# A Perceiver layer in one program: attention begun on half of the keys and queries, norms, gates and the token choice formed anew

## The chip, the core and the metric

The kernel runs on one core of a Trainium2 chip. A core has five engines that run their own instruction queues strictly in order and meet through semaphores: TensorE (matrix products, PE in the profile), VectorE (DVE), ScalarE (ACT), GpSimd (POOL) and SyncE (SP, which here only issues transfers). The metric is the device time of one execution in microseconds, the median of the runs. One execution is also profiled.

## The reference, cut to what matters

`x` is (4, 128, 128): four batches of 128 tokens of 128 features. Three residual blocks follow each other, each on a layer norm of `x`:

```python
# 1: attention, 16 heads of 64, keys and values from ctx (4, 2048, 128), causal
scores = einsum('bhqd,bhkd->bhqk', q, k) * SCALE + (1 - mask) * -10000.0
out = einsum('bhqk,bhkd->bhqd', softmax(scores), v) ... @ w_o
# 2: linear attention with gates
V = x;  K = exp(linear(x, Wk1, bk1))
S = cumsum(K * V, axis=1) / (cumsum(K, axis=1) + 1e-06)
Q = sigmoid(linear(x, Wq1, bq1));  O_ar = S * Q
E = concat([0, V[:, 1:] - O_ar[:, :-1]]);  K2 = sigmoid(0.02 * linear(shifted x, Wk2, bk2) / sqrt(D))
O_ma = cumsum(K2 * E, axis=1) * leaky(Q) shifted
return linear(O_ar + O_ma, Wproj, bproj)
# 3: eight experts; each expert picks its T/8 = 64 likeliest tokens
probs = softmax(xt @ Wg);  _, top_idx = top_k(probs.T, cap)
tok2exp = assigned ? argmax over the experts that picked the token : argmax over all
out = sum over e of gate[e] * (gelu(xt @ W1[e]) @ W2[e])
```

Only the first 128 keys can be seen by 128 queries, so the kernel uses these alone, after it has shown from norms of the weights and of the whole context that no masked score could matter (the guard; where that fails, a general path runs, which these inputs don't enter).

## The kernel before, in words

All is float32 but the masks. The first block projects keys, queries and values: eight products each of 128 x 512 (a chunk `c` of the 1024 inner features against four batches; two heads per chunk). Scores come in eight sets of eight heads: set `u` is batch `u // 2`, half `u % 2` of the heads, and fills two PSUM banks with four heads each. Each bank is a unit: `row_max` on VectorE, four exponentials on ScalarE (`exps`), `row_sum` on VectorE, `scale` on GpSimd, `turn_probs` on TensorE, the copy back (`turned`) on VectorE or ScalarE. `weigh_values(u)` multiplies with the values, `heads_out` copies the result and `post_out(b)` (L975) projects a batch back.

The second block goes batch by batch: `post_x1`, statistics, a norm (three GpSimd steps L428 to L432, then VectorE or ScalarE), `post_turn2`, three gate products (`post_gates`, L989), on ScalarE `K`, `tq` and `tk` (a sigmoid is formed as half a tanh plus a half), then products on GpSimd (L444 to L471), cumulative sums on VectorE (L1400, L1405), a reciprocal (L1409), K2O (L1414), the scan S2 (L1420), Oma (L1426), and `post_proj` on TensorE. The third block: the second norm, logits, `hidden(k)` and `answer(k)` (16 half-steps of each kind; one is two experts of a batch in four products), the router's softmax, 8 rounds of the eight largest on VectorE (`top_round`, L1466, L1469), the choice among ties (`choose`), the gates. For batches 0, 1 and half of 2 the gates become diagonal matrices (`diagonal`) and TensorE adds the experts (`combine`, L1069); the rest VectorE adds (`add_answer`, L1556).

Every engine has its own list of calls in `common`, written out by hand: the order of these lists is the order of the work. A helper such as `take(bank, reader, count)` makes TensorE wait until the last reader of a PSUM bank is through. In the diagonals, `ident` is scaled by a column of `gate`.

## Time and profile before

| | us |
|---|---|
| median of 3 runs (116.09 to 116.9) | 116.16 |
| the profiled execution | 116.39 |
| its span, first to last instruction | 114.6 |
| TensorE busy | 105.1 |
| VectorE, ScalarE, GpSimd busy | 80.6, 72.2, 59.1 |

The profiled execution's own time is 1.8 us more than its span. TensorE's granted clock is at its full level through the whole span but the last slice. TensorE's busy time includes the modelled tail of each product, which overlaps the next one, so the distance between two starts tells more than a duration. An engine's idle time costs something only where another engine waits behind it.

### The profile page before, as it was taken

How to read it: one execution, taken by the hardware profiler on the slowest of the kernel's cores; microseconds unless marked ns; L12 is line 12 of the kernel's file. 1: busy time of each engine (PE TensorE's matmuls, PEld its weight loads, DVE VectorE, ACT ScalarE, POOL GpSimd, SP SyncE). 2: the span in 40 equal slices, each digit the busy share in tenths (PEclk: the TensorE clock that was granted, in tenths of full speed). 3: DMA queues.
4: the chain of work that ended last, by engine and by line, in shares of the span. 5: the costliest groups of instructions: out<-in, count | busy, mean ns of one | idle time of the engine just before them, and what ended most of it. 6: DMA issues, size and time to landing. Idle time of an engine off the chain costs nothing.

```text
span 114.6 us, 2476 instructions
## 1 busy us (share of the span) xinstructions
PE 105.1 (92%) x839; PEld 82.5 (72%) x839; DVE 80.6 (70%) x222; ACT 72.2 (63%) x177; POOL 59.1 (52%) x122
## 2 busy tenths in 40 slices
PE   5999999999899999999899985899999999999930
PEld 2663443855686576978688875799899999988930
DVE  0079859698998967975777676879433499878730
ACT  4022559899999968796963246996479655228500
POOL 7028991045571990369798988888610000006900
PEclk9999999999999999999999999999999999999996
DMA  3899999791000000000000000000000000000012
GB/s 93 315 410 423 423 435 367 283 410 74 0 3 9 3 0 0 0 6 0 0 0 0 6 0 0 0 0 6 0 0 0 6 6 0 0 0 6 6 47 59
DMA packets 3281, 9.72 MB, mean 85 GB/s; under 512 B 576, under 2 KB 1728, under 8 KB 2496
## 3 DMA queue, kind: packets, MB, share of 16 engines
q1 hardware_dynamic: 2976, 9.25, 20.5%
q10 hardware_dynamic: 288, 0.26, 0.8%
q8 instruction: 9, 0.15, 0.5%
q14 instruction: 8, 0.07, 0.2%
HBM read 9.25 MB, written 0.26 MB: 83 GB/s over the span
## 4 chain that ended last, share of the span: by engine, by line
PE 35%; DVE 18%; POOL 17%; ACT 14%; issue 6%; DMA 4%; SPq 1%; POOLq 0%; DVEq 0%; ACTq 0%
ACT probs L603 6%; PE turn_ps L1047 4%; DMA x_sb<-in_x 4%; PE score_ps L932 4%; PE turn_ps L943 4%; PE head_ps L954 4%; PE score_ps L1029 4%; PE misc_ps L975 3%; DVE won L1466 3%; DVE work L1469 3%; PE score_ps L1069 3%; PE misc_ps L866 3%; DVE wsum L1251 2%; POOL rstd L430 2%; POOL causal_b L403 2%
## 5 line engine op out<-in xcount | busy, mean ns | idle before, releaser
L491 POOL TENSOR_TENSOR probs<-probs,rinv 128x512 f32<-128x512 f32 x16 | 16.3, 1039 | 11.8 <-DVE rinv L1357 11.8
L603 ACT ACTIVATE probs<-score_ps,negmax 128x128 f32<-128x128 f32 x64 | 17.8, 408 | 1.9 <-PE turn_ps L943 1.1
L1029 PE MATMUL score_ps<-xfT,w_sb 128*128 128x128 f32 x128 | 16.6, 277 | 0.1
L1029 PEld LDWEIGHTS score_ps<-xfT,w_sb 128*128 128x128 f32 x128 | 15.3, 192 | 0.4 <-ACT probs L673 0.3
L497 POOL TENSOR_SCALAR ctx_sb<-ident,gate 128x128 f32<-128x128 f32 x8 | 4.7, 607 | 20.5 <-DVE gate L1546 20.5
L673 ACT ACTIVATE probs<-score_ps 128x512 f32<-128x512 f32 x16 | 9.2, 593 | 8.3 <-PE score_ps L1029 8.3
L1344 DVE TENSOR_REDUCE negmax<-score_ps 128x4 f32<-128x512 f32 x16 | 10.3, 680 | 1.3 <-PE score_ps L932 1.3
L1355 DVE TENSOR_REDUCE rsum<-probs 128x4 f32<-128x512 f32 x16 | 10.7, 666 | 0.0
L943 PE MATMUL turn_ps<-ident,probs 128*128 128x128 f32 x64 | 9.2, 278 | 0.4 <-ACT probsT L611 0.3
L943 PEld LDWEIGHTS turn_ps<-ident,probs 128*128 128x128 f32 x64 | 7.0, 141 | 2.8 <-issue 1.8
L954 PE MATMUL head_ps<-probsT,v_sb 128*64 128x128 f32 x128 | 8.8, 279 | 0.0
L932 PE MATMUL score_ps<-kT_sb,qT_sb 64*128 64x128 f32 x128 | 8.5, 272 | 0.0
L578 ACT ACTIVATE sq_sb<-ctx_sb 128x1024 f32<-128x1024 f32 x8 | 8.4, 1056 | 0.0
L932 PEld LDWEIGHTS score_ps<-kT_sb,qT_sb 64*128 64x128 f32 x128 | 7.8, 188 | 0.9
L1047 PE MATMUL turn_ps<-w_sb,probs 128*128 128x128 f32 x64 | 8.5, 278 | 0.0
L1047 PE MATMUL score_ps<-w_sb,probs 128*128 128x128 f32 x64 | 8.4, 277 | 0.0
L1243 DVE BATCH_NORM_STATS2 stats<-x_sb 128x6 f32<-128x128 f32 x12 | 3.2, 290 | 6.7 <-DMA x_sb<-in_x 6.4
L1047 PEld LDWEIGHTS turn_ps<-w_sb,probs 128*128 128x128 f32 x64 | 7.8, 192 | 0.0
L954 PEld LDWEIGHTS head_ps<-probsT,v_sb 128*64 128x64 f32 x128 | 6.9, 136 | 1.2 <-issue 0.9
L1047 PEld LDWEIGHTS score_ps<-w_sb,probs 128*128 128x128 f32 x64 | 7.7, 192 | 0.0
L1351 DVE COPY probsT<-turn_ps 128x512 f32<-128x512 f32 x7 | 4.8, 692 | 3.6 <-PE head_ps L954 2.8
L858 PE MATMUL score_ps<-xnT_sb,wq_sb 128*128 128x512 f32 x16 | 7.1, 597 | 0.0
(191 smaller groups left out, 226.9 us busy)
## 6 DMA issues: line engine op xcount, KB each, us to landing
ctx_sb<-in_ctx SPq DMA_DIRECT2D x4, 1024.0 KB, 10.9
w_sb<-in_w SPq DMA_DIRECT2D x2, 1024.0 KB, 18.1
wq_sb<-in_w_q SPq DMA_DIRECT2D x1, 512.0 KB, 5.7
wv_sb<-in_w_v SPq DMA_DIRECT2D x1, 512.0 KB, 10.5
wo_sb<-in_w_o SPq DMA_DIRECT2D x1, 512.0 KB, 14.7
ctxk_sb<-in_ctx_k ACTq DMA_DIRECT2D x2, 128.0 KB, 2.9
wk_sb<-in_w_k SPq DMA_DIRECT2D x2, 128.0 KB, 3.0
x_sb<-in_x SPq DMA_DIRECT2D x1, 256.0 KB, 4.7
```

The lines of the kernel that those rows point to most:

```text
L491: nc.gpsimd.tensor_tensor(probs[:, i % PB], probs[:, i % PB], rinv[:, i, :].unsqueeze(2).to_broadcast([P, 4, T]), ALU.mult).then_inc(scale ...
L578: nc.scalar.activation(sq_sb[:], ctx_sb[:, c], ACT.Square, accum_out=ksum[:, c:c + 1]).then_inc(ctx_squared, 1)
L603: a = nc.scalar.activation(probs[:, i % PB, j, :], score_ps[i % 4][:, j * T:(j + 1) * T], ACT.Exp, bias=negmax[:, i, j:j + 1])
L673: nc.scalar.activation(gelu_sb[:, k % 4].rearrange("p a b -> p (a b)"), score_ps[k % 2][:], ACT.Gelu).then_inc(gelu_done, 1)
L858: nc.tensor.matmul(proj_bank(PROJ_Q + c), wq_sb[:, c * P:(c + 1) * P], xnT_sb[:].rearrange("p b k -> p (b k)"), start=True, stop=True).the ...
L932: m = nc.tensor.matmul(score_ps[(2 * u + par) % 4][:, j * T:(j + 1) * T], qT_sb[r, 4 * hf + j, b * T:(b + 1) * T], kT_sb[r, 4 * hf + j, b ...
L943: t = nc.tensor.transpose(turn_ps[i % 2][:, j * T:(j + 1) * T], probs[:, i % PB, j, :], ident[:])
L954: m = nc.tensor.matmul(head_ps[par * HD:(par + 1) * HD, j * T:(j + 1) * T], v_sb[:, b, 8 * hf + 2 * j + par, :], probsT[:, par, j, :], sta ...
L1029: mm = nc.tensor.matmul(score_ps[k % 2][:, (2 * e2 + f) * T:(2 * e2 + f + 1) * T], w1_sb[:, 2 * ep + e2, f * P:(f + 1) * P], xfT[:, b, :], ...
L1047: mm = nc.tensor.matmul(out_ps(b, e // 4)[:, e % 4 * D:(e % 4 + 1) * D], gelu_sb[:, k % 4, 2 * e2 + f, :], w2_sb[:, e, f, :], start=(f == ...
L1344: nc.vector.tensor_reduce(negmax[:, i, :], four(score_ps[i % 4][:]), AX_X, ALU.max, negate=True).then_inc(maxes, 1)
L1355: nc.vector.tensor_reduce(rsum[:, i, :], probs[:, i % PB], AX_X, ALU.add).then_inc(sums, 1)
```

## The change: what it does

**Order of attention.** Sets are numbered by `UNIT_OF` (batch, half): (0,0), (1,0), (0,1), (1,1), (2,0), (2,1), (3,0), (3,1). Set 0 and 1 need only chunks 0 to 3 of keys and queries. Six query products stand ahead of set 0; the last two, and the values, stand between sets. Keys 6, 7 and queries 4 to 7 go to two other PSUM banks. The copy of the turned `x` goes from VectorE to ScalarE. `w_v` is loaded ahead of the context. The squares of the weights get room in `gate_room`, so the exponentials don't wait for their sums any more; one of the two sums (`weight_norms(0)`) moves to the second block.

**Norms.** GpSimd only forms the power; epsilon is added on VectorE, and every norm of the second and third block is applied on VectorE.

**Second block.** `Q` and `K2` aren't formed as such: `post_weighted` and `post_oar` on VectorE take (tq + 1) and 0.5 into products, K2O is formed from `Oar`.

**Choice of tokens.** The least chosen probability of each expert is spread by TensorE over 128 partitions (`spread_least`), marks are made in the layout of `prob_sb` (`mark`), the rank among ties is counted by products with triangular and all-ones matrices (`rank_ties`).

**End.** ScalarE makes three of the diagonals of batch 1; the output goes out as two transfers, batches 2 and 3 from ScalarE's queue.

```diff
+    UNIT_OF = ((0, 0), (1, 0), (0, 1), (1, 1), (2, 0), (2, 1), (3, 0), (3, 1))
...
-        wsq_sb = probs[:, 0:4].rearrange("p a b c -> p (a b c)").rearrange("p (w h d) -> p w h d", w=2, h=H)
+        gate_room = sb("gate_room", [P, 4, B, T])
+        K_sb, KV_sb, Kc_sb, KVc_sb = (gate_room[:, n] for n in range(4))
+        wsq_sb = gate_room[:].rearrange("p a b c -> p (a b c)").rearrange("p (w h d) -> p w h d", w=2, h=H)
...
+        PROJ_DVE = ("k2", "k4", "k6", "k7", "q1", "q2", "q4", "q6", "v1", "v5", "v6",)
+        PROJ_ACT = ("k1", "k0", "k3", "k5", "q0", "q3", "q5", "q7", "v0", "v2", "v3", "v4", "v7",)
...
-        TURN_DVE = (1, 3, 4, 6, 9, 13, 14)
+        TURN_DVE = (2, 5, 4, 6, 8, 10, 15)
...
-            load_ctx(0)
-            load_ctx(1)
             sp.dma_start(wv_sb[:], w_v).then_inc(ld_wv, 16)
-            load_ctx(2)
-            load_ctx(3)
+            for n in range(GUARD_LOADS):
+                load_ctx(n)
...
-            def norm_factors(b, m, var, r, sh, mv_done, var_done, rstd_done, shift_done):
-
-                pool.wait_ge(mv_done, since(mv_done) + b + 1)
-                nc.gpsimd.tensor_scalar(var[:, b:b + 1], m[:, b, 1:2], EPS_LN, None, ALU.add).then_inc(var_done, 1)
+            def norm_factors(b, m, r, var_done, rstd_done):
+
                 pool.wait_ge(var_done, since(var_done) + b + 1)
-                nc.gpsimd.tensor_tensor(r[:, b:b + 1], var[:, b:b + 1], minus_half[:, 0:1], ALU.pow).then_inc(rstd_done, 1)
-                pool.wait_ge(rstd_done, since(rstd_done) + b + 1)
-                nc.gpsimd.tensor_scalar(sh[:, b:b + 1], m[:, b, 0:1], r[:, b:b + 1], -1.0, ALU.mult, ALU.mult).then_inc(shift_done, 1)
+                nc.gpsimd.tensor_tensor(r[:, b:b + 1], m[:, b, 1:2], minus_half[:, 0:1], ALU.pow).then_inc(rstd_done, 1)
...
-            def gate_levels(b):
...
-                nc.gpsimd.tensor_scalar(Q_sb[:, b], tq_sb[:, b], 0.5, 0.5, ALU.mult, ALU.add).then_inc(Q_done, 1)
...
-                nc.gpsimd.tensor_tensor(QK2_sb[:, b], Q_sb[:, b], K2_sb[:, b], ALU.mult).then_inc(QK2_done, 1)
...
-                nc.gpsimd.tensor_tensor(SQK2_sb[:, b], KVc_sb[:, b], QK2_sb[:, b], ALU.mult).then_inc(SQK2_done, 1)
...
-                nc.gpsimd.tensor_tensor(Oar_sb[:, b], SQ_sb[:, b], Kc_sb[:, b], ALU.mult).then_inc(Oar_done, 1)
...
+            def spread_least():
+
+                pe.wait_ge(least_done, since(least_done) + 1)
+                take(least_bank, gates_done, 1)
+                nc.tensor.transpose(least_bank[:, 0:NE], least[:, 0:1].to_broadcast([NE, P]), ident[0:NE, 0:NE]).then_inc(least_ps, 1)
...
+            def rank_ties():
+
+                pe.wait_ge(ties_done, since(ties_done) + 1)
...
+                pe.wait_ge(eq_done, since(eq_done) + 1)
+                nc.tensor.matmul(rank_bank[:, 0:B * NE], until[:], tie[:].rearrange("p b e -> p (b e)"),
+                                 start=False, stop=False, skip_group_check=True)
...
+            def add_eps(b, m, mv_done, var_done):
+
+                dve.wait_ge(mv_done, since(mv_done) + b + 1)
+                nc.vector.tensor_scalar(m[:, b, 1:2], m[:, b, 1:2], EPS_LN, None, ALU.add).then_inc(var_done, 1)
...
+            def post_weighted(b):
...
+                nc.vector.scalar_tensor_tensor(SQ_sb[:, b], tq_sb[:, b], 1.0, KVc_sb[:, b], ALU.add, ALU.mult).then_inc(SQ_done, 1)
...
+            def post_oar(b):
...
+                nc.vector.scalar_tensor_tensor(Oar_sb[:, b], SQ_sb[:, b], 0.5, Kc_sb[:, b], ALU.mult, ALU.mult).then_inc(Oar_done, 1)
```

Three places in the order of the instructions, as the built programs have them (line, operation, written tile and read tiles, shape, count).

TensorE at the start of attention; `wq_sb` marks query products, `causal_b` and `kT_sb` with `qT_sb` a score set, `wv_sb` value products. Before:

```order
L852 MATMUL score_ps<-ctxk_sb,wk_sb 128x512
L858 MATMUL score_ps<-xnT_sb,wq_sb 128x512 x8
L927 MATMUL score_ps<-causal_b,select_a 128x512 x2
L927 MATMUL score_ps<-causal_b,select_a 128x4x64 x2
L932 MATMUL score_ps<-kT_sb,qT_sb 128x128 x8
L927 MATMUL score_ps<-causal_b,select_a 128x512 x2
L927 MATMUL score_ps<-causal_b,select_a 128x4x64 x2
L932 MATMUL score_ps<-kT_sb,qT_sb 128x128 x8
L866 MATMUL misc_ps<-wv_sb,ctxk_sb 128x512
```

and now:

```order
L868 MATMUL score_ps<-xnT_sb,wq_sb 128x512 x4
L868 MATMUL misc_ps<-xnT_sb,wq_sb 128x512
L868 MATMUL head_ps<-xnT_sb,wq_sb 128x512
L937 MATMUL score_ps<-causal_b,select_a 128x512 x2
L937 MATMUL score_ps<-causal_b,select_a 128x4x64 x2
L942 MATMUL score_ps<-kT_sb,qT_sb 128x128 x8
L937 MATMUL score_ps<-causal_b,select_a 128x512 x2
L937 MATMUL score_ps<-causal_b,select_a 128x4x64 x2
L942 MATMUL score_ps<-kT_sb,qT_sb 128x128 x8
L868 MATMUL misc_ps<-xnT_sb,wq_sb 128x512
L868 MATMUL head_ps<-xnT_sb,wq_sb 128x512
L876 MATMUL misc_ps<-wv_sb,ctxk_sb 128x512
```

Two query products and a value product have moved behind two score sets.

The second block's chain. Before, GpSimd's row for batch 0 (`Oar_sb` is first the weighted sum, then the result):

```order
L444 TENSOR_TENSOR KV_sb<-K_sb,xaT 128x128
L449 TENSOR_SCALAR tq_sb<-tq_sb 128x128
L451 TENSOR_SCALAR tk_sb<-tk_sb 128x128
L454 TENSOR_TENSOR QK_sb<-tq_sb,tk_sb 128x128
L460 TENSOR_TENSOR SQK_sb<-KVc_sb,QK_sb 128x128
L464 TENSOR_TENSOR K2V_sb<-tk_sb,xaT 128x127
L465 TENSOR_TENSOR Oar_sb<-KVc_sb,tq_sb 128x128
L466 TENSOR_SCALAR Q_sb<-tq_sb 128x128
L471 TENSOR_TENSOR Oar_sb<-Oar_sb,Kc_sb 128x128
```

Now VectorE's row from the first sum of K to batch 3's statistics (`gate_room` holds K, K times V and their sums):

```order
L1445 SCALAR_TENSOR_TENSOR gate_room<-ones,gate_room 128x128
L1450 SCALAR_TENSOR_TENSOR gate_room<-ones,gate_room 128x128
L1460 SCALAR_TENSOR_TENSOR Oar_sb<-tq_sb,gate_room 128x128
L1454 RECIPROCAL gate_room<-gate_room 128x128
L1466 SCALAR_TENSOR_TENSOR Oar_sb<-Oar_sb,gate_room 128x128
L1445 SCALAR_TENSOR_TENSOR gate_room<-ones,gate_room 128x128
L1450 SCALAR_TENSOR_TENSOR gate_room<-ones,gate_room 128x128
L1477 SCALAR_TENSOR_TENSOR S_sb<-K2V_sb,K2O_sb 128x127
L1405 TENSOR_TENSOR x_sb<-x_sb,head_ps 128x128
L1284 BN_STATS stats<-x_sb 128x6
L1287 BN_AGGR mv<-stats 128x2
```

The weighted sum and `Oar_sb` are formed on VectorE, directly behind the sums, and GpSimd keeps KV, K2, K2V, Q2 and two of the K2O products.

TensorE around the choice of tokens (`xfT,w_sb`: hidden products; `w_sb,probs`: answers; `ident,sel` and `ident,least`: the turned choice). Before:

```order
L1047 MATMUL turn_ps<-w_sb,probs 128x128 x4
L1029 MATMUL score_ps<-xfT,w_sb 128x128 x4
L1047 MATMUL turn_ps<-w_sb,probs 128x128 x4
L1057 MATMUL misc_ps<-ident,sel 128x40 x2
L1029 MATMUL score_ps<-xfT,w_sb 128x128 x4
L1047 MATMUL turn_ps<-w_sb,probs 128x128 x8
L1069 MATMUL head_ps<-kT_sb,sq_sb 128x128
```

and now:

```order
L1039 MATMUL score_ps<-xfT,w_sb 128x128 x12
L1066 MATMUL misc_ps<-ident,least 128x8
L1039 MATMUL score_ps<-xfT,w_sb 128x128 x4
L1073 MATMUL head_ps<-less,least 128x32
L1076 MATMUL head_ps<-tie,until 128x32
L1079 MATMUL head_ps<-tie,ones_b 128x24
L1079 MATMUL head_ps<-tie,ones_b 128x16
L1079 MATMUL head_ps<-tie,ones_b 128x8
L1039 MATMUL score_ps<-xfT,w_sb 128x128 x4
L1057 MATMUL score_ps<-w_sb,probs 128x128 x4
L1057 MATMUL turn_ps<-w_sb,probs 128x128 x16
L1094 MATMUL score_ps<-kT_sb,ctx_sb 128x128 x4
```

The turned choice stood ahead of the last hidden step, with two answers behind that step. Now the least is turned one hidden step earlier, five small products stand ahead of the last hidden step, and five answers behind it.

## Rows read from the trace of the kernel before

**Rows 1.** The page: its head and the busy time of each engine.

```profile
span 114.6 us, 2476 instructions
...
PE 105.1 (92%) x839; PEld 82.5 (72%) x839; DVE 80.6 (70%) x222; ACT 72.2 (63%) x177; POOL 59.1 (52%) x122
```

**Rows 2.** Busy time (and instructions) of each engine in three stretches; first the stretch and its length.

```profile
12.87:20.17 7.30, 7.10 (x18) 2.95 (x17) 6.07 (x9) 4.74 (x11) 4.83 (x16) 1.00 1.00 403
64.03:71.31 7.28, 5.60 (x43) 4.87 (x42) 4.64 (x17) 3.59 (x10) 6.29 (x18) 1.00 0.01 2
71.31:83.30 11.99, 11.46 (x99) 10.64 (x97) 9.17 (x31) 9.38 (x17) 9.72 (x24) 1.00 0.00 1
```

**Rows 3.** The chain that ended last: start us, us, what.

```profile
33.55 1.02 PE head_ps L954 x16
...
36.48 0.88 PE turn_ps L943 x8
37.36 0.86 PE misc_ps L866 x2
38.22 0.43 PE score_ps L927 x4
38.65 0.89 PE score_ps L932 x16
39.54 1.05 PE head_ps L866 x2
...
46.14 1.79 PE misc_ps L975 x16
...
54.08 0.88 PE misc_ps L989 x6
...
87.80 0.89 PE score_ps L1029 x8
...
98.26 0.22 DVE least L1490
...
107.69 0.22 PE head_ps L1069 x2
```

**Rows 4.** VectorE's groups by form; the number behind the comma is one's mean in ns.

```profile
L1409 DVE RECIPROCAL Kc_sb<-Kc_sb 128x128 f32<-128x128 f32 x4 | 3.8, 938 | 0.0
...
L1400 DVE TENSOR_TENSOR_SCAN Kc_sb<-ones,K_sb 128x128 f32<-128x128 f32 x4 | 2.0, 505 | 0.6 <-ACT K_sb L630 0.6
...
L1420 DVE TENSOR_TENSOR_SCAN S_sb<-K2V_sb,SQK_sb 128x127 f32<-128x127 f32 x4 | 2.0, 490 | 0.1
L1405 DVE TENSOR_TENSOR_SCAN KVc_sb<-ones,KV_sb 128x128 f32<-128x128 f32 x4 | 1.8, 457 | 0.4 <-POOL KV_sb L444 0.4
...
L1426 DVE TENSOR_TENSOR Oma_sb<-S_sb,Q_sb 128x127 f32<-128x127 f32 x4 | 1.4, 344 | 0.1
```

**Rows 5.** VectorE in order of time, 78.9 to 83.6 us: start, length, line, operation.

```profile
79.05 0.71 DVE L1420 TENSOR_TENSOR_SCAN S_sb<-K2V_sb,SQK_sb 128x127 f32<-128x127 f32 x1
...
81.22 0.29 DVE L1431 TENSOR_TENSOR x_sb<-x1b_sb,misc_ps 128x128 f32<-128x128 f32 x1 [0.32 <-PE misc_ps L998]
...
81.87 0.18 DVE L1246 BATCH_NORM_AGGREGATE mv<-stats 128x2 f32<-128x6 f32 x1
83.22 0.35 DVE L1383 TENSOR_SCALAR xn_sb<-x_sb,mv,rstd 128x128 f32<-128x128 f32 x1 [1.17 <-POOL rstd L430]
```

**Rows 6.** TensorE in order of time, the same columns.

```profile
89.42 0.27 PE L1015 MATMUL head_ps<-ident,prob_sb 128*40 128x128 f32 x1
...
109.60 0.39 PE L1069 MATMUL head_ps<-kT_sb,sq_sb 128*128 128x128 f32 x2
```

**Rows 7.** DMA issues: KB of each, median us from issue to landing.

```profile
wk_sb<-in_w_k SPq DMA_DIRECT2D x2, 128.0 KB, 3.0
...
out<-x_sb SPq DMA_DIRECT2D x1, 256.0 KB, 3.4
```

**Rows 8.** ScalarE in order of time, 68 to 70 us.

```profile
68.78 0.37 ACT L630 ACTIVATE K_sb<-misc_ps,ab_sb 128x128 f32<-128x128 f32 x1 [0.41 <-PE misc_ps L989]
```

## What I predicted before the changed kernel had run

> **What bounds the kernel now.** I read the page first, then the engines' table by stretches, then the chain of waits, then what VectorE spends per form, and last single instructions in order of time. The page says that TensorE is busy for 92% of a span of 114.6 us and that no other engine passes 70% [rows 1]. So the question is where TensorE still waits. The table by stretches answers it [rows 2]: the eight query products run back to back (7.10 us busy of 7.30), but from 64.03 to 71.31 TensorE is busy for 5.60 of 7.28 us, and from 71.31 to 83.30 for 11.46 of 11.99. The first of these stretches is where the second block's gates stand, the other where feed-forward products begin to fill the holes. Busy time flatters TensorE, since each record's end reaches into the next, so work is priced below by the pieces of the chain.
>
> The prices, from the chain of waits, in which TensorE's pieces follow each other [rows 3]: a score set is 0.43 (mask) and 0.89, so 1.32 us; a value product 0.86 to 1.05, of which I take 0.95; a pair of turned units 0.88; eight heads' weighting of values 1.02; an output product of one batch 1.79; three gate products 0.88 with a start, of which I take 0.8; a feed-forward half-step (`hidden` or `answer`) 0.89; one combining step 0.22. A query product is 7.30 / 8 = 0.91 [rows 2]. None of these changes. The sum of TensorE's work is nearly the same in both kernels, so everything that the change can give or take lies in waits.
>
> **The start of attention.** Score set 0 now stands behind six query products in place of eight, and its banks and copies are free by then: the query that it needs last (q3) is made at about 12.87 + 4 x 0.91 = 16.5 and copied by 17.1. It starts at 12.87 + 6 x 0.91 = 18.3 against 20.17 [rows 2]. Moving the mask selects ahead of the first norm's power costs nothing, since GpSimd idles there; the weight-norm reduction that is left on VectorE ahead of the first row maximum ends (about 19.1) before set 0 does (19.6). Loading w_v before the context delays only the squares, which nobody waits for. The first two units' exponentials then run about 2 us earlier. TensorE's own work isn't shortened by this; it gets a lead for the chain score, maximum, exponential, sum, scaling, turning.
>
> **To the first gates.** In the new order TensorE does nearly the whole attention before the first gates: two query products (1.8), 8 score sets (10.6), 8 value products (7.6), 16 turned units (7.0, and 0.6 for eight separate starts), 7 weightings (7.1), 3 output products (5.4), one turned batch (0.15) and gates (0.8) are 41.0 us. I walked the in-order queues of ScalarE and VectorE against it. Some 1.0 us of waits remains, the largest where score set 4 waits for the sixth unit's exponentials, behind a query copy. So gates(0) end at 18.3 + 41.0 + 1.0 = 60.3, far later than now (54.96, the end of that row in [rows 3]); the lead sits in the attention work that is already done.
>
> **The four batches' gate chains.** From there all four batches pass through VectorE almost together. The change takes from GpSimd four full-size products per batch and two small steps per norm, and gives VectorE two full-size ones per batch (`post_weighted`, `post_oar`), and one epsilon addition per norm. GpSimd, which is busy now for 6.29 of 7.28 and 9.72 of 11.99 us of the two stretches [rows 2] and stands in the chain of waits there, stops being the bound; VectorE becomes it. Its work from `post_ksum(0)` to the last scan, from the per-form rows [rows 4]: 4 reciprocals at 0.94, 8 sums at 0.505 and 0.457, 4 scans at 0.49, and for the 8 new products and 2 of K2O no row of their own, so I bound them by 0.29 (a residual sum, which has one operand in PSUM [rows 5]) and 0.49 (a scan), and take the 0.344 of the `Oma` product, the nearest in shape and operands. That is 3.75 + 2.02 + 1.83 + 1.96 + 3.44 = 13.0. Three groups of a residual sum with its statistics are 0.83 each from the start of the sum to the end of the aggregate [rows 5], and 0.1 for the added epsilon: 2.8. Three norms at 0.35 to 0.41 and two small maxima are 1.4. Together 17.2 us. K(0) is there at 60.5, so the last scan ends at 77.7, the last `Oma` (GpSimd, 0.45 with its handoff) at 78.15, and x2 of the last batch can start at 78.4 against 81.22 [rows 5]: **2.8 us earlier**. Bounds of this term: with the new products at 0.29 and VectorE helped by overlaps, x2 at 77.5; with 0.49 and every scan at the longest that occurs (0.71 [rows 5]), 80.8.
>
> **From the last x2 to the selection.** The norm is shorter: today 2.35 us pass from x2's start (81.22) to the end of the norm (83.22 + 0.35) [rows 5], through three GpSimd steps. One stays (0.6), so I count 2.0. But TensorE is what ends last here: behind the last projection it still has 7 half-steps (6.2), the guard's products (0.3), two logits, two turns and two turned probabilities (0.85) until `post_probs(1)`: 78.4 + 7.35 = 85.75, against 89.42 + 0.27 = 89.69 [rows 6]. That is **3.9 us earlier**.
>
> **Selection to the end.** The eight top rounds don't change. Now 98.48 (the end of `least`) [rows 3] minus 89.69 is 8.8 us; the new order gives TensorE ten half-steps (8.9) meanwhile, so both arrive together. Behind `least` five full-width steps over 40 rows go, and the ties are counted by five tiny products. It saves some 2 us of VectorE's chain, and I cost that at nothing on the path: after `least` TensorE still has 0.35 (spreading), 0.89, 0.5 (rank), 0.89, 5 x 0.89 and 20 combining steps at 0.22 = 11.5 us, against 109.99 (the end of the last combining row) - 98.48 = 11.5 now [rows 3, 6]. What covers the shorter gates is the row of `answer` products; the diagonals that ScalarE takes over are ready before their turn, since gates end some 3 us before the first combining step. Two end effects: the twelve `add_answer` steps still fit beside this, and the output leaves as two transfers of 128 KB instead of one of 256 KB. A 256 KB store takes 3.4 us to land, 128 KB loads 3.0 [rows 7], and the first half goes early: 0.3 us gained, between 0 and 0.6.
>
> **The sum.** 3.9 + 0.3 - 0.1 (small products of the rank, priced by nothing nearer than tiny matmuls) = 4.1 us off the profiled execution's 116.39, which is 112.3. That execution stood 0.23 above the median of 116.16, so I forecast **112.1** for the median. Around it, its own range is 110.9 to 113.6.
>
> **Rivals.**
> - *TensorE's lead is whole* (chance 0.15). If VectorE's 17.2 us overlap better than a plain sum, TensorE never waits after 60.3, and the end comes near my walk with bare prices: 110.3. For it: from 83.30 on the chain of waits is almost only TensorE at 0.89 a step. Against it: four batches' reciprocals stand on one engine.
> - *VectorE and GpSimd hold each other up* (0.19). The trace shows it: the scan of `S2` has a mean of 0.49, and one of the same form ran for 0.71 beside GpSimd [rows 4, 5]. In the new order GpSimd works beside VectorE through the whole stretch. If each of the 22 to 26 two-input instructions there loses 0.08 more, 2 us go: 114.1. The Trainium skill, page "SBUF — State Buffer", section on practical consequences of the ports, says of this that "a DVE instruction with two SBUF inputs contends with a GpSimd instruction that reads SBUF", and that the later one blocks fully; by it, each new VectorE product could wait for a whole GpSimd product. This speaks against moving products to VectorE. The trace agrees that the same form's time scatters; it can't show how often it would happen in another order.
> - *The chains run one after the other* (0.07), which ends slower. Today two batches (2 and 3) take from K at 68.78 to x2 of the last at 81.22: 12.4 us, 6.2 each [rows 5, 8]. The change starts all four only at 60.3. At 17.2 us the rate is 4.3 per batch; if the handoffs VectorE, GpSimd, VectorE, GpSimd, TensorE don't overlap and it stays at 5.8, the last x2 starts at 60.3 + 23.2 = 83.5 in place of 81.22, and the end is 116.2 + 2.3 - 0.3 = 118.2. The point from which this decides is 5.2 us per batch.
> - *The lead is lost on the way* (0.09). In-order waits stand in attention too: ScalarE's `turned(9)` waits for the weighting of set 3, with the last two units' exponentials queued behind it, and VectorE's `turned(2)` likewise with four row maxima. If these cost 3 to 4 us more than the 1.0 that I counted, gates(0) end at 64 and the time is 115.5 to 116.5. It is also what comes of the change if it only moves work about.
>
> The forecast's own chance is 0.5. About 1% (1.2 us) is what a measurement can tell from no change. From these cases: faster 0.84, within 1% 0.09, slower 0.07. The range that should hold 8 in 10 reaches from the whole lead to past the port rival: **110.0 to 115.0**.
>
> **What would show it.** Score set 0 at about 18.3; the first gates' end near 60; VectorE busy nine tenths from 61 to 78, with the new products near 0.35 each; GpSimd with pauses there; TensorE's largest holes between 61 and 70, before `turn2` of the last batch and `turn3` of the first; the turned probabilities near 85.7; `least` and TensorE's thirteenth `hidden` step meeting within 0.5 us near 94.5; no wait of TensorE in the combining steps. I'd be wrong if gates(0) end after 62, if the new products take 0.5 us or more, or if TensorE stands at the spreading product for over 1 us.

## The result

| | before | changed |
|---|---|---|
| median, us | 116.12 (4 runs, 116.06 to 116.9) | 114.67 (4 runs, 114.33 to 115.13) |
| profiled execution | 116.39 | 115.13 |
| its span | 114.6 | 113.3 |
| its mean granted clock | 0.990 | 0.976 |

The ratio is 0.988, with an interval from 0.984 to 0.992: faster by 1.45 us. I had forecast 4.1. The direction and the wide range (110.0 to 115.0) hold; the narrow one around the forecast (110.9 to 113.6) doesn't, and the gain is about a third of the forecast. Every ratio here leaves out executions more than 1.5% above the fastest of their kernel, among them all in which TensorE's clock stayed low longest (mean 0.960 to 0.968).

### The profile after

The page's head and the row of TensorE's granted clock in tenths, 40 equal slices:

```profile
span 113.3 us, 2458 instructions
...
PE 104.6 (92%) x844; PEld 83.2 (73%) x844; DVE 77.6 (68%) x224; ACT 72.9 (64%) x179; POOL 47.7 (42%) x85
...
PEclk9999999999999999999999999599999999999996
```

TensorE is busy for 0.5 us less than before [rows 1], GpSimd for 11.4 less, VectorE for 3.0 less. New is the 5 in the clock's row. The table by stretches of the changed kernel (columns as in [rows 2]; the third number from the end is the granted clock), chosen by what it shows:

```profile
60.00:70.00 10.00, 7.37 (x61) 6.04 (x58) 8.36 (x24) 6.78 (x21) 8.30 (x18) 1.00 0.01 2
70.00:74.00 4.00, 4.00 (x23) 4.00 (x23) 2.19 (x5) 2.86 (x6) 2.43 (x6) 0.57 0.00 0
74.00:84.00 10.00, 10.00 (x91) 9.65 (x91) 7.94 (x31) 6.41 (x12) 2.69 (x5) 1.00 0.01 2
84.00:109.00 25.00, 24.95 (x220) 24.44 (x220) 16.27 (x67) 15.55 (x35) 2.95 (x5) 1.00 0.02 5
```

From 60 to 70 TensorE is busy for 7.37 of 10 us; from 70 on it never stands still again, but from 70 to 74 at a mean clock of 0.57. TensorE in order of time shows both (in brackets the idle time before, and who ended it):

```profile
17.66 0.50 PE L937 MATMUL score_ps<-causal_b,select_a 64*128 64x512 bf16 x4
...
61.64 0.91 PE L999 MATMUL misc_ps<-xaT,aw_sb 128*128 128x128 f32 x6 [0.46 <-ACT xaT L618]
...
64.90 0.46 PE L1005 MATMUL misc_ps<-aw_sb,Oar_sb 128*128 128x128 f32 x2 [0.46 <-ACT xaT L618]
65.64 0.49 PE L1008 MATMUL misc_ps<-aw_sb,Oma_sb 128*128 128x128 f32 x2 [0.29 <-POOL Oma_sb L486]
...
68.03 0.91 PE L999 MATMUL misc_ps<-xaT,aw_sb 128*128 128x128 f32 x6 [0.77 <-ACT xaT L618]
...
69.65 0.36 PE L1018 MATMUL head_ps<-wg_sb,xfT 128*128 128x8 f32 x2 [0.52 <-ACT xfT L636]
69.87 3.37 PE L1039 MATMUL score_ps<-xfT,w_sb 128*128 128x128 f32 x16
...
73.45 0.52 PE L1008 MATMUL misc_ps<-aw_sb,Oma_sb 128*128 128x128 f32 x2
...
87.94 0.27 PE L1025 MATMUL head_ps<-ident,prob_sb 128*40 128x128 f32 x1
...
107.45 1.50 PE L1094 MATMUL head_ps<-kT_sb,sq_sb 128*128 128x128 f32 x12
```

There are the waits: 0.46, 0.46, 0.29, 0.77 and 0.52 us, 2.50 in all. Then `hidden(0)` and `hidden(1)` (16 products) need 3.37 us, at about half speed: the granted clock is 0.50 from 71 to 73, the lower of its two levels, 1.2 in place of 2.4 GHz. The last two rows answer to [rows 6]: the turned probabilities end at 88.21 (before 89.69), the last combining steps end at 107.45 + 1.50 = 108.95 (before 109.60 + 0.39 = 109.99).

VectorE's groups, which answer to [rows 4]:

```profile
L1454 DVE RECIPROCAL gate_room<-gate_room 128x128 f32<-128x128 f32 x4 | 3.7, 937 | 0.0
...
L1477 DVE TENSOR_TENSOR_SCAN S_sb<-K2V_sb,K2O_sb 128x127 f32<-128x127 f32 x4 | 1.7, 436 | 0.1
L1466 DVE SCALAR_TENSOR_TENSOR Oar_sb<-Oar_sb,gate_room 128x128 f32<-128x128 f32 x4 | 1.5, 381 | 0.3
...
L1460 DVE SCALAR_TENSOR_TENSOR Oar_sb<-tq_sb,gate_room 128x128 f32<-128x128 f32 x4 | 1.4, 360 | 0.1
```

The two new products take 0.381 and 0.360 us against the 0.344 that I took. The scan of `S2` fell from 0.490 to 0.436. The store that answers to [rows 7], now two of half the size:

```profile
out<-x_sb ACTq DMA_DIRECT2D x1, 128.0 KB, 3.1
out<-x_sb SPq DMA_DIRECT2D x1, 128.0 KB, 2.6
```

### The profile page after: what moved, and what is told of

The parts are those of the page before. It is cut to its first block, busy times and chain, and to the rows that moved or that the text cites. A ratio compares the mean times of both kernels' runs of the same rounds, so it can differ in the third digit from the quotient of the medians.

```text
span 113.3 us, 2458 instructions
## 1 busy us (share of the span) xinstructions
PE 104.6 (92%) x844; PEld 83.2 (73%) x844; DVE 77.6 (68%) x224; ACT 72.9 (64%) x179; POOL 47.7 (42%) x85
## 4 chain that ended last, share of the span: by engine, by line
PE 85%; POOL 4%; ACT 4%; issue 2%; DVE 1%; POOLq 0%; ACTq 0%
PE score_ps L1039 14%; PE turn_ps L1057 6%; PE score_ps L1057 6%; PE head_ps L964 6%; PE turn_ps L953 6%; PE score_ps L942 6%; PE misc_ps L985 5%; PE misc_ps L876 4%; PE score_ps L868 3%; PE score_ps L850 3%; PE misc_ps L835 3%; PE score_ps L937 3%; PE score_ps L1094 2%; PE score_ps L847 2%; ACT probs L600 2%
## 5 line engine op out<-in xcount | busy, mean ns | idle before, releaser
L1039 PE MATMUL score_ps<-xfT,w_sb 128*128 128x128 f32 x128 | 17.7, 293 | 0.0
L1039 PEld LDWEIGHTS score_ps<-xfT,w_sb 128*128 128x128 f32 x128 | 16.5, 206 | 0.0
L498 POOL TENSOR_SCALAR ctx_sb<-ident,gate 128x128 f32<-128x128 f32 x5 | 3.0, 609 | 19.0 <-DVE gate L1595 19.0
L953 PE MATMUL turn_ps<-ident,probs 128*128 128x128 f32 x64 | 8.7, 277 | 0.0
L1057 PE MATMUL turn_ps<-w_sb,probs 128*128 128x128 f32 x64 | 7.8, 276 | 0.0
L614 ACT ACTIVATE ctx_sb<-head_ps 128x512 f32<-128x512 f32 x8 | 4.8, 594 | 3.3 <-PE head_ps L964 3.3
L446 POOL TENSOR_TENSOR rstd<-mv,minus_half 128x1 f32<-128x1 f32 x8 | 4.7, 590 | 4.6 <-DVE mv L1292 4.5
```

The costliest lines, as they stand in the source:

```text
L953: t = nc.tensor.transpose(turn_ps[i % 2][:, j * T:(j + 1) * T], probs[:, i % PB, j, :], ident[:])
L1039: mm = nc.tensor.matmul(score_ps[k % 2][:, (2 * e2 + f) * T:(2 * e2 + f + 1) * T], w1_sb[:, 2 * ep + e2, f * P:(f + 1) * P], xfT[:, b, :], ...
L1057: mm = nc.tensor.matmul(out_ps(b, e // 4)[:, e % 4 * D:(e % 4 + 1) * D], gelu_sb[:, k % 4, 2 * e2 + f, :], w2_sb[:, e, f, :], start=(f == ...
```

## The experiments

**A measure for profiled runs.** Medians of one kernel scatter here by up to 0.4 us, and single runs by more than 1. One part of it is visible: the start of TensorE's third chunk of keys moves from 6.21 to 7.49 us between profiled executions. The first two chunks before it always start at 4.34 (4.27 in the kernel before) and are the same eight products, but they take 2.03 us in one profile (the kernel without reciprocals) and 3.31 in another (the one with two rank products):

```profile
4.34 2.03 PE L847 MATMUL score_ps<-ctxk_sb,wk_sb 128*128 128x256 f32 x8
...
4.34 3.31 PE L847 MATMUL score_ps<-ctxk_sb,wk_sb 128*128 128x256 f32 x8
```

I therefore compare profiles by the distance from the third chunk's start to the end of the last combining step. Rows of the changed kernel's second profile (the experiment that repeats it):

```profile
6.85 3.60 PE L850 MATMUL score_ps<-ctxk_sb,wk_sb 128*128 128x512 f32 x8
...
106.46 1.50 PE L1094 MATMUL head_ps<-kT_sb,sq_sb 128*128 128x128 f32 x12
```

that is 106.46 + 1.50 - 6.85 = 101.11. In the same way before has 102.85 and the first profile of the change 102.24. Without a fall of the clock four kernels that differ only in idle products and in one step of GpSimd's order have the same distance within 0.05 us (101.08 to 101.13), so a difference of 0.1 us counts, although each is one profile. Ratios below are to the kernel before on the same chip, with their 95% intervals.

### 1. Is it the clock?

**The changed kernel again.**

> The changed kernel as it is, on the same chip as the last three. Theory A: its runs show mean clocks of 0.96 to 0.985 in most executions, and with the time of the key load (where the first products of the third key chunk start, 6.7 to 7.5 us) taken off it is 1.2 us or more slower than with the waits filled. If the clock costs nothing, the medians are equal within 0.2.

Measured: 0.988 [0.986, 0.991], and mean clocks of 0.961, 0.975 (three times), 0.997 and 0.999. The profiled execution is one of those without the fall; the stretch that took 3.37 us takes 2.03:

```profile
68.17 0.91 PE L999 MATMUL misc_ps<-xaT,aw_sb 128*128 128x128 f32 x6 [0.77 <-ACT xaT L618]
...
69.80 0.36 PE L1018 MATMUL head_ps<-wg_sb,xfT 128*128 128x8 f32 x2 [0.52 <-ACT xfT L636]
70.01 2.03 PE L1039 MATMUL score_ps<-xfT,w_sb 128*128 128x128 f32 x16
...
72.44 0.49 PE L1008 MATMUL misc_ps<-aw_sb,Oma_sb 128*128 128x128 f32 x2 [0.18 <-POOL Oma_sb L486]
```

The five waits are those from above (0.29 to 0.77); one of 0.18 for `Oma` of batch 1 is new. What differs is the clock: 102.24 against 101.11, so **the fall costs 1.13 us** in that profile. Whether it comes varies from one execution to the next, and so does its length. In the first profile the clock is low from about 70.3 to 73.7 us. In the four profiles with a mean clock of 0.960 to 0.968 it falls already within the wait of 0.77 (in one of them 0.1 us behind it) and stays low for 6.7 us; that costs 2.2 us (103.34, in the kernel with one store, against 101.11).

**Idle products in all five waits.**

```diff
+            def warm(n):
+                pe.wait_ge(probs_done, since(probs_done) + UNITS)
+                for _ in range(n):
+                    nc.tensor.matmul(score_ps[3][:, 0:256], blank[:, 0:P], blank[:, 0:256], start=True, stop=True)
...
+                warm(3)
                 post_gates(1)
...
+                warm(3)
                 post_proj(0)
...
+                warm(6)
                 post_gates(3)
...
+                warm(4)
                 post_logits(0)
```

> Theory A, the clock: the changed kernel's granted clock stands at its half level (0.50) from about 70.3 to 73.6 us, behind pieces in which TensorE waited (61.2 to 70); the ten products of hidden(0) and hidden(1) take 3.37 us there in place of 1.8. With 18 idle bf16 products of 0.1 us each put into five of those waits (into a PSUM bank that nobody reads) the clock stays at 1.00 up to 74, hidden(0) and hidden(1) take 1.8 to 2.0 us together, and the time falls by 1.2 to 1.7 us against the changed kernel's 114.67, to 113.0 to 113.5. Theory B, another engine binds behind the drop (Oma of batch 1 is ready only at 72.2, the first gelu at 72.5): the clock is mended, but TensorE then waits there; 0.5 us or less is gained, 114.2 or more. Theory C, the drop isn't tied to the waits: the clock still falls, and the time is 114.6 to 115.0.

Two more stand ahead of the product of batch 0's `Oma`. Measured: 0.989 [0.985, 0.992], 114.52 us, distance 101.08, mean clock 0.994 or more in all six runs. Theory A holds for the clock and the distance, and B for the median, which did not move. The two don't contradict each other: the profile that I had compared with was one with the fall, and three of the changed kernel's ten executions have none.

**Only in the last two waits.** Against the kernel above:

```diff
-                warm(3)
                 post_gates(1)
...
-                warm(3)
                 post_proj(0)
```

> The changed kernel with idle products only in the last two waits ahead of the clock's fall (six before the gates of batch 3, four before the first logits). If it is these two waits (0.77 and 0.52 us) that the clock follows, its mean stays at 0.99 or more in all runs, as with all five waits filled. If the earlier waits (61 to 66) count as well, runs with a mean of 0.96 to 0.985 remain, as in the changed kernel (0.974 to 0.977 in three of four runs).

Measured: 0.987 [0.984, 0.990], distance 101.11, nine runs, all at 0.994 or more. These two waits suffice.

Over all runs: the changed kernel and its four variants without idle products in these waits (one store, two rank products, 16 idle products at the end, eight query products) had a mean clock of 0.985 or less in 29 of 47 executions (0.962 or less in 12); with idle products (six kernels, all five places or the last two) in none of 45, the lowest being 0.991. The kernel before never went below 0.988 in the 66 executions beside these. That idle products keep the clock up is shown. That it buys time in the median is not; it takes away the executions of the changed kernel at 117 us.

### 2. Which engine sets the second block's pace?

**Oar back on GpSimd** (with the waits filled; the factor 0.5 is left out, so the output is wrong by it).

```diff
-    nc.vector.scalar_tensor_tensor(Oar_sb[:, b], SQ_sb[:, b], 0.5, Kc_sb[:, b], ALU.mult, ALU.mult)
+    nc.gpsimd.tensor_tensor(Oar_sb[:, b], SQ_sb[:, b], Kc_sb[:, b], ALU.mult)
```

> All five waits filled, and the second of the two new products (Oar) back on GpSimd (without its constant factor 0.5, so the output is off by that). The prediction's theory, VectorE is the bound of the stretch from 60 to 78: VectorE is relieved of 4 x 0.3 us and TensorE's waits there (some 2.5 us) shrink; 0.3 to 1 us faster than with all waits filled (ratio to before 0.980 to 0.985 against 0.989). Rival, the chain of handoffs through GpSimd sets the waits: GpSimd gets 4 x 0.45 us more, in line; 0.5 to 1.5 us slower (0.993 to 1.002).

Measured: 0.991 [0.988, 0.994], distance 101.98 against 101.08. Taking work from VectorE made it 0.9 us slower; TensorE's waits for `Oma` of batches 0 and 1 are now 0.48 and 0.58, on GpSimd. This is the way that the rival said, and the ratio stays short of its 0.993.

**Q2 on ScalarE** (waits filled).

```diff
-    nc.gpsimd.tensor_scalar(Q2_sb[:, b], tq_sb[:, b], c, c, ALU.mult, ALU.add)
+    nc.scalar.activation(Q2_sb[:, b], tq_sb[:, b], ACT.Copy, scale=c, bias=c)
```

> All five waits filled, and the leaking gate Q2 formed on ScalarE in place of GpSimd. By the rival (GpSimd's chain sets the waits) GpSimd is relieved of 4 x 0.30 to 0.47 us in line, the second gate, K2V and Oma of batch 0 come 0.4 us earlier, and 0.3 to 0.8 us are gained (ratio 0.982 to 0.986). If VectorE is the bound, nothing changes (0.987 to 0.990). If the waits behind 61 are TensorE's own turn, norm and copy chain (xaT), nothing changes either, and the two waits of TensorE before Oma shrink alone.

Measured: 0.986 [0.981, 0.990], distance 101.29. The wait for `Oma` goes, but a wait of 0.38 for the copy of the turned batch stands in its place, and one of 0.42 for the first gelu appears. Taking work from GpSimd gains nothing either. ScalarE got that work and now holds TensorE, so the run doesn't say what GpSimd's relief alone would be worth.

**The prediction's theory itself: VectorE without three reciprocals** (late waits filled).

```diff
-    nc.vector.reciprocal(Kc_sb[:, b], Kc_sb[:, b])
+    wide = T if b == 0 else 1
+    nc.vector.reciprocal(Kc_sb[:, b, 0:wide], Kc_sb[:, b, 0:wide])
```

> The changed kernel with the ten late idle products, and the reciprocals of batches 1 to 3 reduced to one column each (their averages are then not divided; VectorE has some 2.6 us less work from 65 to 78). The prediction's theory, VectorE's sum is the bound: 2 us or more faster than the same kernel with the reciprocals (ratio 0.970 or less against 0.987). Theory now, in this order TensorE's own work and its round trips end last: less than 0.7 us (0.981 to 0.987).

Measured: 0.990 [0.987, 0.994], outside both expectations; the last paragraph of this document shows why the ratio is a poor measure here. The median span is 112.5 us in both kernels, and the distance is 101.16 against 101.11 with the reciprocals. From the start of the key chunk to the end of the last projection it is 72.77 against 72.73:

```profile
6.21 3.60 PE L850 MATMUL score_ps<-ctxk_sb,wk_sb 128*128 128x512 f32 x8
...
78.59 0.39 PE L1008 MATMUL misc_ps<-aw_sb,Oma_sb 128*128 128x128 f32 x2
```

Engines from the first sum to the last scan, the stretch that I had called bound by VectorE: with the reciprocals, and without (the third pair of numbers is VectorE's):

```profile
59.97:77.70 17.73, 16.01 (x134) 14.22 (x131) 15.14 (x44) 11.67 (x30) 11.81 (x25) 1.00 0.01 2
59.74:77.51 17.77, 16.05 (x134) 14.15 (x131) 12.79 (x44) 11.70 (x30) 11.87 (x25) 1.00 0.01 2
```

VectorE's busy time falls from 15.14 to 12.79 us, by 2.35, the stretch is as long as before, and the end doesn't move by 0.1 us. **VectorE is not the bound in this order.** That is the experiment that refutes the step.

### 3. Are the waits a matter of order?

**Oma of batch 1 ahead of batch 3's second gate** (all waits filled).

```diff
-    twice_second_gate(3)
     post_oma(1)
+    twice_second_gate(3)
```

> As the kernel with idle products in the waits, and GpSimd forms Oma of batch 1 ahead of batch 3's second gate, which makes it ready at about 71.2 in place of 72.2. Theory B: once the clock stays up, this is the next wait; 0.4 to 0.6 us less than the idle products alone. Theory A alone: no difference to the idle products alone (within 0.2).

Measured: 0.987 [0.984, 0.989], distance 101.13. TensorE's wait for `Oma` goes; one of 0.23 for the first gelu takes its place. Nothing is gained.

**Batch 0 first.** Its K2O and Oma go to VectorE, directly behind its sums; turned batches 1 to 3 and gates 2 and 3 get other PSUM banks.

```diff
-    turn2_ps = (misc_ps, misc_ps, misc_ps, misc_ps)
-    gate_ps = (misc_ps, misc_ps, head_ps, misc_ps)
+    turn2_ps = (misc_ps, score_ps[3], score_ps[2], score_ps[3])
+    gate_ps = (misc_ps, misc_ps, turn_ps[0], turn_ps[1])
```

TensorE's list is now `post_gates(0)`, `post_turn2(1)`, `weigh_values(7)`, `post_turn2(2)`, `post_gates(1)`, `post_out(3)`, `post_proj(0)`, `post_gates(2)`, five idle products, `post_turn2(3)`, four more, `post_turn3(0)`, `post_gates(3)`, `post_logits(0)`, `hidden(0)`. VectorE does all of batch 0, then `post_x1(3)`, `post_x2(0)` with their statistics, and only then batch 1. Q2 is on ScalarE.

> Theory, what the changed kernel loses against the forecast are TensorE's waits from 60 to 72 (2.9 us), and they come from the order: batch 0's chain stands behind batch 1's and 2's on VectorE and GpSimd, and each turned batch is followed at once by the products that need its copy. Here batch 0 goes first to its Oma (K2O and Oma on VectorE), turned batches 1 to 3 and gates 2 and 3 get banks of their own and other work between, Q2 is formed on ScalarE, and nine idle products stand in the one wait that should remain. Expected: first hidden product about 2 us earlier (68.1 against 70.0), 0.4 to 1 us of that lost again where the third hidden step waits for the first gelu; the time 1 to 1.6 us under the changed kernel, ratio to before 0.974 to 0.980. Rival, VectorE's 17.2 us bind (the prediction's theory): then the last Oma comes no earlier, TensorE waits ahead of the last projections, and the ratio stays at 0.985 to 0.989.

Measured: 0.979 [0.975, 0.983], 113.92 us; distance 100.59. `hidden(0)` starts 1.67 us earlier (61.49 from the key chunk, against 63.16):

```profile
7.05 3.60 PE L851 MATMUL score_ps<-ctxk_sb,wk_sb 128*128 128x512 f32 x8
...
66.63 0.33 PE L994 MATMUL score_ps<-ident,xn_sb 128*128 128x128 f32 x1 [0.43 <-DVE xn_sb L1433]
...
68.54 2.03 PE L1042 MATMUL score_ps<-xfT,w_sb 128*128 128x128 f32 x16
...
71.08 0.49 PE L1011 MATMUL misc_ps<-aw_sb,Oma_sb 128*128 128x128 f32 x2 [0.28 <-POOL Oma_sb L486]
72.01 1.16 PE L1042 MATMUL score_ps<-xfT,w_sb 128*128 128x128 f32 x8 [0.44 <-ACT probs L656]
...
75.26 0.49 PE L1011 MATMUL misc_ps<-aw_sb,Oma_sb 128*128 128x128 f32 x2
```

From there to the end of the last projection it takes 1.15 us more than the change (10.71 against 9.56): TensorE waits 0.28 for `Oma` of batch 1, 0.44 for the first gelu, and some 0.25 for `Oma` of batch 2. So 0.52 of the 1.67 us arrive. The theory holds on the order, and the ratio is in its range; the rival, by which the ratio stays at 0.985 or more, fails. VectorE now runs from 60.58 (`post_ksum(0)`) to 78.17 (the last scan) almost without a gap, 17.6 us, with three products more than in the changed kernel.

**The same without idle products.**

> The same order without the nine idle products. If a single wait of 1.3 us lets TensorE's clock fall as in the changed kernel, runs with a mean clock under 0.985 appear and the median is 0.5 to 1 us over the same order with the idle products; if it takes the row of five waits, both are equal within 0.2.

Measured: 0.979 [0.974, 0.983], 113.64 us, distance 100.58. The mean clock is 0.980 and 0.981 in two of six executions; in the profiled one, where it didn't fall, TensorE waits 0.98 and 0.58 us there. Fewer waits than five may be enough, but no execution with the low clock was profiled. Neither expectation holds whole: low clocks appear, but the median isn't worse. Both versions beat the changed kernel and the one before; they can't be told apart.

**Batch 0 first, without the three reciprocals.** The same reduction as above.

> The same reduction in the kernel with batch 0 first. There VectorE runs nearly without a gap from 60.6 to 78.2 (17.6 us). If it shares the bound there, 0.4 to 1 us are gained (0.971 to 0.976 against 0.979); if only TensorE's order and the first gelu bind, 0.2 or less.

Measured: 0.983 [0.978, 0.987], distance 100.19 against 100.59. The wait for the first gelu grows to 0.82. In this order VectorE is worth 0.40 us to the end: a bound beside TensorE, no more. The ratio doesn't show it: it is no better than 0.979, and the intervals overlap.

**Two K2O on GpSimd.** VectorE's list against batch 0 first; the two K2O go to GpSimd, and `Oma` of batch 1 comes from there to VectorE:

```diff
                 post_oar(1)
-                post_k2o(1)
-                post_s2(1)
                 post_ksum(2)
+                post_s2(1)
+                post_oma(1)
...
                 post_oar(2)
-                post_k2o(2)
-                post_s2(2)
                 norm3(1)
+                post_s2(2)
```

> Batch 0 first, K2O of batches 1 and 2 on GpSimd behind other VectorE work, Oma of batch 1 on VectorE: VectorE gives 2 x 0.29 and takes 0.32, the handoff ahead of the second projection (0.28 us of TensorE's waits) goes. 0.2 to 0.5 us faster than batch 0 first alone (0.975 to 0.977 against 0.979), or the same if the first gelu's wait takes it.

Measured: 0.991 [0.988, 0.994], distance 101.12, the whole gain lost. TensorE waits 0.38 for `Oma` of batch 1 and 0.65 for that of batch 2. The two K2O take 0.29 us each from VectorE, and the handoffs through GpSimd cost more than that.

### 4. The end

**Sixteen idle products more** between the turned probabilities and the spreading product.

> The changed kernel with 16 idle products of 0.107 us (1.7 us) added on TensorE between the turned probabilities and the choice's spreading product. If TensorE alone ends last there (the trace after shows least waiting 0.56 us for it), the time rises by 1.7 us, to 116.2. The prediction had both meet within 0.5 us; if the choice of tokens bound, it would rise by 1.1 or less.

Measured: 1.003 [0.999, 1.006] against the changed kernel's 0.988: 1.7 us. Its profile has the long fall of the clock, as has that of the kernel with one store below: distances 105.03 and 103.34, 1.69 us. TensorE alone ends last there.

**Two of the five rank products.** The three with the all-ones matrix are left out.

> The changed kernel without three of the five products that count the rank among ties (ties across batches are then not ranked). The prediction priced all five at 0.1 us. The trace has them from 98.43 to 99.02. If they lie on TensorE's path with their duration, three of them give back 0.25 to 0.4 us: 114.3 to 114.4; by the prediction's price, 0.05.

Measured: 0.987 [0.984, 0.990]. Its profile has the longest fall of the clock, as has that of the next kernel, so these two are compared: distances 103.30 and 103.34. Three products are worth 0.04 us. My expectation spread the row's 0.59 us evenly over five products, and it was wrong. TensorE in order of time, in the kernel with one store, where all five stand:

```profile
100.19 0.40 PE L1065 MATMUL head_ps<-less,least 8*128 8x32 f32 x2
100.53 0.19 PE L1068 MATMUL head_ps<-tie,until 128*128 128x32 bf16 x1
100.57 0.22 PE L1071 MATMUL head_ps<-tie,ones_b 128*128 128x24 bf16 x3
100.64 1.03 PE L1031 MATMUL score_ps<-xfT,w_sb 128*128 128x128 f32 x7
```

From start to start the float32 product of the least takes 0.34, the triangular one 0.04, the three last 0.07: 0.45 in all.

**One store of 256 KB.**

```diff
-    OUT_SYNC = (0, 1)
+    OUT_SYNC = (0, 1, 2, 3)
```

> The changed kernel with its output in one transfer of 256 KB, as before. The prediction credited the two transfers with 0.3 us (0 to 0.6): 114.95. If the last transfer's landing doesn't depend on its size, 114.67 stays.

Measured: 0.991 [0.989, 0.994]. From the last combining step's end to the end of the span it has 4.59 us, the change 4.35 and 4.34, before 4.61. The two stores give some 0.26 us; the prediction said 0.3. The ratios (0.991 and 0.988) lie that way, but their intervals overlap.

### 5. The start

**All eight query products ahead of set 0.**

> The changed kernel with all eight query products ahead of score set 0 again, as before the change. TensorE's work is the same, only its order differs. The prediction gave the earlier start (1.9 us) its worth as a lead over the exponentials; by it, set 0 starts 1.8 us later and 0.5 to 1.9 us come back as waits before the first gates. Rival: TensorE had no waits there before either (0.2, 0.35 and 0.22 us in all from 12.9 to 54), so the lead was worth little: 0.5 us or less, ratio 0.988 to 0.992.

Measured: 1.006 [1.003, 1.010]. This isn't a clean undoing: query product 7 and, two score sets later, the first value product need banks whose copies aren't through, and TensorE waits 0.69 and then 1.47 us for them:

```profile
19.51 1.13 PE L868 MATMUL head_ps<-xnT_sb,wq_sb 128*128 128x512 f32 x2 [0.69 <-ACT qT_sb L583]
...
24.65 1.10 PE L876 MATMUL misc_ps<-wv_sb,ctxk_sb 128*128 128x512 f32 x2 [1.47 <-DVE qT_sb L1341]
...
30.55 0.50 PE L937 MATMUL score_ps<-causal_b,select_a 64*128 64x512 bf16 x4 [0.23 <-ACT probs L600]
```

These 2.16 us come from banks, not from a lost lead. Against the kernel with one store, whose clock fell about as long, the distance grows by 2.53 (105.87 and 103.34): the waits arrive in full, and 0.4 us is left for everything else that a later set 0 does. From set 4 on TensorE waits as in the change (0.23). So my rival fits on the lead (0.5 us or less) and was wrong on the ratio. What the new order gives against the kernel before isn't shown by this run, since that kernel had eight query products ahead of set 0 without these waits (0.20 us in all ahead of set 0).

## Why the prediction was wrong, step by step

**Start of attention: right.** Set 0 starts at 17.66 in the first profile (forecast 18.3). From the third key chunk, that is 10.95 us, where the forecast has 11.16.

**To the first gates: right, by two errors that cancel.** They end at 59.76 (forecast 60.3), 42.10 us behind set 0's start (forecast 42.0). But TensorE is busy for 41.81 of them and waits for 0.3, where I had 41.0 and 1.0: the bare prices leave out starts, and I counted too many waits.

**The four batches' gate chains: this step failed**, in its claim that "GpSimd [...] stops being the bound; VectorE becomes it" and that x2 of the last batch starts at 78.4. VectorE's sum wasn't too small (17.2 forecast; the order with batch 0 first needs 17.6 for the same work and three products more, so it was rather some 0.5 us too large; the new products are 0.36 and 0.38). It simply isn't full in the changed order. In the profile without the fall, from its first sum to its last scan and, as forecast, from 61 to 78:

```profile
60.38:78.10 17.72, 14.91 (x124) 13.38 (x121) 15.14 (x44) 11.66 (x30) 11.81 (x25) 1.00 0.01 2
61.00:78.00 17.00, 14.19 (x112) 12.86 (x112) 14.62 (x42) 11.07 (x28) 11.24 (x25) 1.00 0.01 2
...
79.61 0.29 DVE L1488 TENSOR_TENSOR x_sb<-x1b_sb,misc_ps 128x128 f32<-128x128 f32 x1 [0.59 <-PE misc_ps L1008]
```

It is busy for 15.14 of 17.72 us (and for 0.86 of the stretch in which I had nine tenths), and x2 of the last batch waits 0.59 us for TensorE's projection. In the changed order another sum is larger, which I never made: TensorE's own work with its round trips. From gates(0) to the last projection it has, at my own prices, a weighting (1.0), three gates (2.4), an output product (1.8), eight half-steps (7.1), four projections (1.8), and turned batches and logits (1.1): 15.2 us. In the profile without the fall the stretch from 59.89 to 79.57 is 19.7: 2.7 of it are waits and 1.8 are starts and tails that my prices left out. Of the waits, 2.2 are four round trips, in which a turned batch goes to ScalarE and back while nothing else is ready, and 0.5 are for `Oma` from GpSimd. 15.2 seemed to lie under VectorE's 17.2 with room; 19.7 doesn't. In the profile without the fall x2 of the last batch starts at 79.61, 72.76 from the key chunk, where the forecast has 78.4 - 7.14 = 71.26: 1.5 us. I named these waits in the prediction ("TensorE's largest holes between 61 and 70") and priced them at nothing, because I held them to lie beside VectorE's work. The reciprocals' experiment says the opposite. I also had them in the wrong place: they stand behind a turned batch, ahead of the products that need its copy, and not before it. What binds next, once the order removes them, is VectorE and the first gelu on ScalarE together: a wait of 0.44 us, and 0.82 without the reciprocals.

**From the last x2 to the turned probabilities:** 7.35 forecast, 7.61 measured. **From there to the end of TensorE:** 20.4 forecast (the 20.30 of before and 0.1), 20.74 measured in both profiles of the change. The walk had 0.85 for spreading and rank, and they take 0.15 and 0.45 from start to start. What it had too low are the 17 half-steps (15.1, measured 15.7) and the 20 combining steps (4.4, measured 4.6): again prices without starts. Together the two stretches are 0.6 over. That selection and TensorE meet within 0.5 us was nearly right (`least` waits 0.56 us), and the added products confirm that TensorE is last.

**The output: right** (some 0.26 for 0.3).

**Not in the prediction: the clock.** 1.13 us in the first profile. I had seen the clock at full level throughout before and took it for granted. With waits in before of 0.36, 0.90 and 0.27 us between 67 and 70.4 it stayed up; with the change's row of waits it fell in most executions.

The account in distances: forecast 99.05, measured 102.24. The difference of 3.2 is 1.5 for the gate chains, 0.6 for the two later stretches, and 1.13 for the clock. What the change really gives without the fall is 102.85 - 101.11 = 1.7 and the store's 0.26.

**The rivals.** That VectorE and GpSimd hold each other up did not come true as a cost: the scan of `S2` is faster than before (0.436 for 0.490). By the rule of the Trainium skill, "SBUF — State Buffer", section "Who interferes with whom", on the shared port, it would have been slowed. The scans still scatter (0.39 to 0.69), and no run isolated that. "TensorE's lead is whole" fell with the same missing sum. A check that the page offered would have warned me of both: before has TensorE busy for 93.5 of the 97.1 us from the first query product to its last product,

```profile
12.87:110.00 97.13, 93.50 (x809) 76.35 (x808) 74.34 (x204) 68.46 (x173) 52.40 (x106) 1.00 0.14 54
```

so all waits together are 3.6 us, and my forecast moved TensorE's end by 3.8 while it counted 1.0 us of new waits. The same row of the changed kernel without the fall:

```profile
12.47:107.96 95.49, 92.36 (x814) 76.25 (x813) 72.95 (x207) 68.68 (x173) 38.69 (x59) 1.00 0.15 58
```

Its waits are 3.1 us in all. Of the 1.6 us that this stretch is shorter, only 0.5 come from waits, and 1.1 from less busy time of TensorE, although the prediction said that everything "lies in waits". No run isolates where these 1.1 us come from.

## What to carry to other kernels

Before naming a new bound, sum the work of the engine that was the old one over the same stretch, with its waits, and compare; and compare the whole forecast with that engine's total idle time. A queue that is in order loses time at round trips (turn, copy, multiply) unless independent work stands between them: that is what the order with batch 0 first does, and it is worth 0.5 us (by the distance) to 1 us (by the ratio) more than the change. Prices taken from rows in which an engine runs on without a break leave out the starts behind a change of work; here that was 0.8 us in 41, 1.8 in 15 and 0.8 in 19.5. A row of short waits can also cost the clock of what follows; a few idle products in them guarded against it here.

## What the hardware showed

TensorE's granted clock went to its lower level within or behind a row of waits of 0.3 to 0.8 us each with work between them (in the first profile TensorE was busy for 3.83 of the 6 us from 64 to 70), in 29 of 47 executions; the mean clock of such an execution was 0.960 to 0.985. In the kernel before it was busy for 3.47 of the 5 us from 66 to 71, and the clock stayed up in all executions. The same instructions with the same waits within 0.02 us had the fall in one profile and not in the next. The Trainium skill, "TensorE: Matmul & The Clock Gate", Part 1, says that the monitor's window runs freely and does not restart with a kernel; by it, when in that window the waits fall decides. The runs agree, in that nothing else differed; they don't prove it. Of the six profiles of the change and its four variants, the three with the earliest fall (68.2 to 68.7) are also the three whose first key products took longest (3.11 to 3.31 us against 2.54 to 2.67), which would fit; six profiles are too few to show it.

Executions differ by up to 1.3 us in how fast TensorE does its first key products: each takes 634 ns in some profiles and 379 in others, most profiles have both, and the weight loads beside them take 337 or 190 ns. In the fall behind 70 us weight loads of the same size take up to 333 ns, so at the start it is the lower level too, though the profile's row of the clock says 1.00 there. That row can't be trusted for the first microseconds; durations of equal products can.

In five kernels (the idle products only in the last two waits, without reciprocals, and the three with batch 0 first and idle products) the time outside the span is 1.9 to 3.3 us where the others have 1.7 to 2.1, and most in the kernel without reciprocals; this is why its ratio (0.990) is worse than its distance. What that is stays open.
